# A 1/127 constant moved from a PSUM word to an SBUF word of its own, in the quantised feed-forward stage of a four-layer block

### Which function is being tuned?

```python
def act_quant(x):
    scale = 127.0 / jnp.clip(jnp.max(jnp.abs(x), axis=-1, keepdims=True), 1e-05)
    return jnp.clip(jnp.round(x * scale), -128, 127) / scale

def bit_linear(x, w):
    xq = x + jax.lax.stop_gradient(act_quant(x) - x)
    wq = w + jax.lax.stop_gradient(weight_quant(w) - w)
    return jnp.einsum('bsd,hd->bsh', xq, wq)

def _L0_ffn_ref(x, w1, conv_w, conv_b, w2):
    h = bit_linear(x, w1)
    h = depthwise_conv1d(h.transpose(0, 2, 1), conv_w, conv_b)
    h = h.transpose(0, 2, 1)
    h = jax.nn.silu(h)
    return bit_linear(h, w2)

x = x + jnp.tanh(g_xattn[0]) * _L0_xattn_ref(_layernorm(x, axis=-1), ctx_1024, ctx_1024)
x = x + jnp.tanh(g_ffn[0]) * _L0_ffn_ref(_layernorm(x, axis=-1), L0_ffn_w1, L0_ffn_conv_w, L0_ffn_conv_b, L0_ffn_w2)
x = x + jnp.tanh(g_xattn[1]) * _L1_xattn_ref(_layernorm(x, axis=-1), ctx_1024, ctx_1024, L1_xattn_Wq, L1_xattn_Wk, L1_xattn_Wv)
x = x + jnp.tanh(g_ffn[1]) * _L1_ffn_ref(_layernorm(x, axis=-1), ...)
```

### Which lines change?

A new SBUF tile `level` of 128 x 1 float32 (4 bytes per partition) is allocated after `out_back`. The single write of 1/127 during the preparation goes there and not into `magic[:, 1:2]`, and the two operations per group that multiply by 1/127 read it from there. `magic` is otherwise as it was. The tiles of the stage that are allocated after `level` may get other addresses; the number and order of instructions stay.

```diff
         out_back = sb("out_back", [P, 1])
+        level = sb("level", [P, 1])
...
                 then(nc.vector.memset(magic[:], MAGIC))
-                then(nc.vector.memset(magic[:, 1:2], 1.0 / 127.0))
+                then(nc.vector.memset(level[:], 1.0 / 127.0))
...
-                    nc.vector.scalar_tensor_tensor(out=peak_mid[:], in0=peak_mid[:], scalar=1e-5, in1=magic[:, 1:2].broadcast_to([P, GT]),
+                    nc.vector.scalar_tensor_tensor(out=peak_mid[:], in0=peak_mid[:], scalar=1e-5, in1=level[:, 0:1].broadcast_to([P, GT]),
                                                    op0=ALU.max, op1=ALU.mult).then_inc(mid_ok, 1)
...
-                    nc.vector.scalar_tensor_tensor(out=peak_in[:], in0=peak_in[:], scalar=1e-5, in1=magic[:, 1:2].broadcast_to([P, GT]),
+                    nc.vector.scalar_tensor_tensor(out=peak_in[:], in0=peak_in[:], scalar=1e-5, in1=level[:, 0:1].broadcast_to([P, GT]),
                                                    op0=ALU.max, op1=ALU.mult).then_inc(in_ok, 1)
```

### What does the profiler show before the change?

One profiled execution on the slowest core, in us unless ns is written; L12 is line 12 of the kernel. 1 busy time (PEld: TensorE's weight loads), 2 busy tenths in 40 slices (PEclk: granted clock), 3 DMA queues, 4 the chain that ended last, 5 costly groups with the idle time before them and its releaser, 6 DMA issues. The chain is left out here.

```text
span 1899.7 us, 52438 instructions
## 1 busy us (share of the span) xinstructions
PE 1595.9 (84%) x20058; PEld 1092.0 (57%) x20058; DVE 1567.1 (82%) x2986; ACT 1182.1 (62%) x1912; POOL 861.2 (45%) x930
## 2 busy tenths in 40 slices
PE   1899999646677667757999999996899999999998
PEld 0677777423444444435777777775566566565565
DVE  6899999757888888876888888886888888888885
ACT  1789999548878877725888888886332332333332
POOL 1455555316777777762333333332233333333332
PEclk9999999869999999978999999998899999999999
DMA  9100000100000000000002000000122221211211
GB/s 318 38 3 3 3 3 3 47 0 1 1 0 0 0 0 0 0 17 1 3 3 69 2 2 2 2 2 2 46 100 68 91 75 56 100 67 63 99 61 67
DMA packets 45470, 67.43 MB, mean 35 GB/s; under 512 B 6272, under 2 KB 36736, under 8 KB 45312
## 3 DMA queue, kind: packets, MB, share of 16 engines
q1 hardware_dynamic: 45024, 65.05, 10.2%
q10 hardware_dynamic: 288, 0.00, 0.0%
HBM read 56.39 MB, written 8.65 MB: 34 GB/s over the span
## 5 line engine op out<-in xcount | busy, mean ns | idle before, releaser
L638 ACT ACTIVATE a_exp<-a_score_t 128x1024 f32<-128x1024 f32 x256 | 262.5, 1025 | 83.1 <-PE a_score_t L448 82.3
L563 DVE TENSOR_REDUCE a_maxes<-a_score 128x8 f32<-128x1024 f32 x256 | 310.9, 1215 | 0.6 <-PE a_score L431 0.6
L1528 POOL TENSOR_TENSOR e_a_parts<-e_act,e_a_parts 128x512 f16<-128x512 f32 x128 | 153.3, 1197 | 332.3 <-ACT e_a_parts L1499 332.3
L1499 ACT ACTIVATE e_a_parts<-e_act 128x512 f16<-128x512 f32 x128 | 80.6, 630 | 313.7 <-DVE e_act L1331 308.9
L1076 POOL TENSOR_TENSOR b_hidden<-b_hidden,b_shifted 128x508 f32<-128x508 f32 x128 | 161.6, 1262 | 146.8 <-DVE b_hidden L929 146.8
L1213 PE MATMUL e_up_ps<-e_n_turned,e_up_t 128*128 128x512 f16 x768 | 187.9, 381 | 9.7 <-DVE e_act L1327 9.7
L1227 PE MATMUL e_out<-e_down_t,e_a_parts 128*128 128x256 f16 x1536 | 188.4, 273 | 0.8 <-POOL e_a_parts L1528 0.8
L1213 PE MATMUL e_gate<-e_n_turned,e_gate_t 128*128 128x512 f16 x768 | 187.9, 381 | 0.2 <-issue 0.2
L1227 PEld LDWEIGHTS e_out<-e_down_t,e_a_parts 128*128 128x128 f16 x1536 | 149.6, 98 | 39.0 <-POOL e_a_parts L1528 1.1
L1083 POOL TENSOR_TENSOR b_hidden<-b_hidden,b_scales 128x512 f32<-128x512 f32 x128 | 168.1, 1318 | 3.0 <-ACT b_scales L1058 3.0
L696 POOL TENSOR_TENSOR a_split<-ctx,a_split 128x256 f16<-128x256 f16 (+1 forms) x64 | 43.0, 671 | 268.6 <-ACT a_split L655 268.6
(11 more groups left out here) (204 smaller groups left out, 4020.8 us busy)
## 6 DMA issues: line engine op xcount, KB each, us to landing
ctx<-e_weights SPq DMA_DIRECT2D x64, 512.0 KB, 5.6
out<-x SPq DMA_DIRECT2D x16, 512.0 KB, 3.0
x<-in_x SPq DMA_DIRECT2D x3, 2048.0 KB, 16.9
ctx<-in_ctx SPq DMA_DIRECT2D x1, 4096.0 KB, 26.8
ctx<-in_ctx SPq DMA_DIRECT2D x1, 3072.0 KB, 16.5
b_raw<-in_L_ffn_w SPq DMA_DIRECT2D x2, 1024.0 KB, 7.1
x<-in_x SPq DMA_DIRECT2D x1, 1536.0 KB, 16.4
ctx<-in_ctx SPq DMA_DIRECT2D x1, 1024.0 KB, 13.4
```

What stands on the lines that cost most here:

```text
L563: nc.vector.tensor_reduce(maxes[:, p * PAIRS:(p + 1) * PAIRS], score[:, :].rearrange("p (h k) -> p h k", k=P), AX.X, ALU.max).then_inc(max ...
L638: nc.scalar.activation(exp32[:, u % 2, 2 * p:2 * p + 2, :], score_t[:, :].rearrange("p (g n) -> p g n", g=2), ACT.Exp, scale=DH ** -0.5 / ...
L1528: nc.gpsimd.tensor_tensor(a_parts[:, e % 4, 1, :], act3[:, e % 2, :], a_parts[:, e % 4, 0, :], ALU.subtract).then_inc(alo_ok, 1)
```

### How long did it take before?

| | |
|---|---|
| median of 3 runs | 1901.42 us (1897.2 to 1901.86) |
| profiled execution: its own time | 1901.42 us |
| profiled execution: span | 1899.7 us |
| PE matmul busy | 1595.9 us (84%) |
| VectorE (DVE) busy | 1567.1 us (82%) |
| ScalarE (ACT) busy | 1182.1 us (62%) |
| GpSimd (POOL) busy | 861.2 us (45%) |

### What did the forecast say?

Hand-overs between engines and VectorE's own work were taken to bound the feed-forward stage. The 32 changed operations, bounded by -0.9 and +0.8 us, summed to about -0.3 us; forecast 1901 us, range 1895.5 to 1907 us.

### Faster or slower?

Run time went up by 0.53%.

The changed kernel takes 1908.63 us (median of 6 runs, 1907.08 to 1913.4) against 1899.33 us (1897.2 to 1901.86) for the kernel before (median of 6 runs, the three of the table above among them). The ratio, worked out from all runs of both sides and so not quite the quotient of the medians, is 1.0053 with a 95% interval of 1.0037 to 1.0068: slower by half a per cent, some 7 to 13 us. The profiled execution took 1907.65 us with a span of 1905.9 us, 6.2 us more than the span before.

The account below looks back on a forecast made before the run.

Parts of the forecast that it names:

- In this stage no engine is full, hand-overs and VectorE's order decide: Feed-forward stage: only longer or shorter hand-overs or VectorE's own work reach the end; VectorE idles 24.4 us in 240.
- The all-SBUF form takes between 131 and 182 ns: L954 and L965, 32 short operations: 158 ns with one PSUM operand, claimed 131 to 182 ns all in SBUF.
- sum of about -0.3 us: Net effect claimed for the 32 operations, between bounds of -0.9 us and +0.8 us if every nanosecond reaches the end.
- The strongest way to a slower kernel is a hold by GpSimd, 32 x 0.6 us = 19 us, 1920 us: Both operations held up by GpSimd's traffic like L1001 (1445 ns against median 846); slower by over 0.3% got 0.06.
- the short neighbours: All-SBUF 128x4 operations near L954 and L965, means under 185 ns, taken as a sign against the GpSimd hold.
- Addresses of the later tiles get a small chance: Other tiles of the feed-forward stage may move by a few bytes; no size given, small chance on either side.

### Why was the prediction wrong?

The prediction said 1901 us, between 1895.5 and 1907, with 88% for no difference. The kernel takes 1908.63 us, 0.53% more than before (0.37 to 0.68).

**The main cause.** The token-scale operation (the peak of the hidden row, clipped and times 1/127) had one operand in PSUM and ran in 158 ns beside a GpSimd operation of 1.27 us. With both operands in SBUF it is held until that operation ends: mean 1084 ns, 16 times, which is 14.8 us more of VectorE's time, and about half of it reaches the end. With only this operation changed the kernel was slower by a ratio of 1.0042 (1.0026 to 1.0057), and with its other operand moved to PSUM in turn, the constant still in SBUF, the operation took 162 ns and the loss was gone (0.9992, 0.9979 to 1.0005).

**"In this stage no engine is full, hand-overs and VectorE's order decide": right.** TensorE, VectorE and ScalarE wait for each other in short stretches, and a VectorE delay of 1 us lengthened a group of 512 tokens by half of that.

**"The all-SBUF form takes between 131 and 182 ns": this is the step that failed.** The bound came from three neighbours on the same 128x4 shape with everything in SBUF, all in the input-scale chain. Two of them, the last products of the chain (131 and 162 ns), ran in a pause of GpSimd at all 16 places, where there is nothing to be held by. The third, the product of the peak with rstd (mean 182 ns), was already held in the kernel before, only not for long:

```profile
L963 DVE TENSOR_TENSOR b_peak_in<-b_peak_in,rstd x16: 161/178/271, 399.9 to 779.1; 128x4 f32<-128x4 f32 x16
...
415.87 1.27 POOL L1076 TENSOR_TENSOR b_hidden<-b_hidden,b_shifted 128x508 f32<-128x508 f32 x1 [0.44 <-DVE b_hidden L929]
416.88 0.27 DVE L963 TENSOR_TENSOR b_peak_in<-b_peak_in,rstd 128x4 f32<-128x4 f32 x1
...
487.57 1.27 POOL L1083 TENSOR_TENSOR b_hidden<-b_hidden,b_scales 128x512 f32<-128x512 f32 x1
488.68 0.18 DVE L963 TENSOR_TENSOR b_peak_in<-b_peak_in,rstd 128x4 f32<-128x4 f32 x1
```

The first line gives its shortest, median and longest time (161, 178 and 271 ns). At three places GpSimd was idle and it took 161 to 163 ns. At the other 13 it started when a GpSimd operation had 0.16 to 0.25 us to go and ended 16 to 22 ns behind it. So the 182 ns that were taken as the upper bound hold a short wait for GpSimd, and say nothing of what a long one costs. For the input-scale operation the estimate was right (162 ns). The token-scale operation is another place in the schedule, and the trace of the kernel before showed it. Its timeline there, at 491 us:

```profile
490.30 1.26 POOL L1076 TENSOR_TENSOR b_hidden<-b_hidden,b_shifted 128x508 f32<-128x508 f32 x1 [1.45 <-DVE b_hidden L929]
...
491.38 0.21 DVE L952 TENSOR_REDUCE b_peak_mid<-b_chunk_peaks 128x4 f32<-128x32 f32 x1
491.52 1.27 POOL L1083 TENSOR_TENSOR b_hidden<-b_hidden,b_scales 128x512 f32<-128x512 f32 x1
491.63 0.16 DVE L954 SCALAR_TENSOR_TENSOR b_peak_mid<-b_peak_mid,b_magic 128x4 f32<-128x4 f32 x1
...
491.82 0.18 DVE L957 RECIPROCAL b_scale_mid<-b_peak_mid 128x4 f32<-128x4 f32 x1
...
492.47 0.75 DVE L929 SCALAR_TENSOR_TENSOR b_hidden<-b_hid,b_taps,b_hidden 128x508 f32<-128x508 f32 x1 [0.47 <-ACT b_shifted L1038]
```

GpSimd has just begun when L954, the token-scale operation, starts, and the multiplication has 1.16 us to go. At all 16 places a GpSimd operation is running then, at 13 of them a tenth of a microsecond old; at the input-scale operation none is, 16 times out of 16. The unheld reciprocal beside it has one SBUF tensor and says nothing on an operation with two. The forecast's "sum of about -0.3 us" has no working either (its bounds, -0.9 and +0.8 us, lie around zero), but that is too small to matter.

**"The strongest way to a slower kernel is a hold by GpSimd, 32 x 0.6 us = 19 us, 1920 us": the mechanism was right, the weight and the price were not.** It got at most 6%, because the short neighbours seemed to speak against it, the held one among them. The price of 0.6 us was the difference of two held times: of the 16 roundings of the centred input only the first ran with GpSimd idle, in 694 ns, and the median of 846 and the longest of 1445 ns were both beside GpSimd operations. The hold comes 16 times, not 32; it costs a mean of 0.93 us, because at 13 places the operation starts a tenth of a microsecond behind GpSimd's; and about half of it falls into time in which VectorE had to wait anyway, 0.47 us before the convolution in the timeline above. The sum from the groups at full TensorE clock is 0.49 us for each (51.46 us for two before, 52.43 after), over 16 groups 7.8 us at most, less for the first and the last, whose holds are shorter. With the constant back in PSUM, an added reduction of 1.2 us at this place that reads only PSUM and that nothing holds lengthened groups to 26.17 to 26.24 us as the hold did (26.18 to 26.25, before mostly 25.68 to 25.78), and that kernel was slower by a ratio of 1.0035 (1.0019 to 1.005). So what is paid is VectorE's lost time; no sign of further harm to GpSimd was found (861.2 us busy before, 861.8 after).

**"Addresses of the later tiles get a small chance": they cost nothing that shows.** With the tile added and only the input-scale operation reading it, the ratio was 1.0005 (0.9996 to 1.0015).

**What stays open.** Part of the spread and perhaps of the loss comes with TensorE's clock. In this stage it falls from 2.4 to 1.2 GHz for short spells after TensorE has waited. Three stretches of the kernel before show one such spell: TensorE busy for 0.23 us of 1.8 at full clock, then busy all the time at half of it, then back at full clock (start and end in us, length; busy us and instructions of PE, PEld, DVE, ACT, POOL; granted clock):

```profile
551.40:553.20 1.80, 0.23 (x3) 0.06 (x1) 1.80 (x4) 1.72 (x3) 1.76 (x2) 1.00 0.00 0
553.80:556.80 3.00, 3.00 (x13) 1.84 (x11) 1.89 (x3) 1.87 (x4) 2.58 (x3) 0.50 0.00 0
557.40:560.40 3.00, 3.00 (x23) 2.02 (x20) 1.46 (x3) 2.48 (x7) 2.50 (x2) 1.00 0.00 0
```

Some groups with such a spell are longer by about 1.4 us: a group of the kernel before with a granted clock of 0.94 lasted 27.17 us, one after with 0.88 lasted 27.87 us. The number of these long groups doesn't separate the two profiled executions, each has five among the twelve from the fourth input-scale operation to the last. The twelve take 315.9 us before and 322.4 after: the seven short ones are longer by 0.45 us on average, the five long ones by 0.66, which is as much as the 6.2 us between the spans. Still, from 434 to 834 us the granted clock was 0.97 before and 0.93 after: after the change it also fell in five of the short groups, without making them longer (26.25 us at 0.93 and at 1.00). TensorE's busy time in the twelve groups, 218.3 us before and 227.5 after, goes with that. And executions differ in the number of long groups: three, five and eight of twelve in the profiled kernels without a delay on VectorE, four, five, seven and eight in those with one. No run held the clock fixed, so its share of the 7 to 9 us between the medians was not isolated.

The Trainium skill, "SBUF — State Buffer", section "Who interferes with whom", also states that `tensor_scalar` can enter a 2-port mode, and that VectorE in such a mode contends with GpSimd. The run in which the token-scale operation was a tensor_scalar with both numbers in the instruction agrees as far as it goes: the operation took a mean of 1089 ns, and the kernel was slower by a ratio of 1.0045 (1.0029 to 1.0061); no trace tells in which mode it ran.

### What carries over to other kernels?

Before an operand of a VectorE operation is moved from PSUM to SBUF, look in the timeline at what GpSimd does at that very place, each time the operation runs: with two SBUF tensors even four elements waited for the whole of GpSimd's running operation (158 ns became 1084 ns). A neighbour of the same shape is a fair price only if it runs beside the same work of the other engine, and its spread tells more than its mean: 161 to 271 ns on four elements was the sign that such operations are held. A constant that is kept in a PSUM bank can be what keeps an operation free of GpSimd. Of a delay of 0.96 us of VectorE in a group, 0.49 us were paid here even though no engine was full.

### What did the runs show of the hardware that was not expected?

- A tiny operation is held too. One on 128x4 with two SBUF tensors took up to 1185 ns beside a 1.27 us GpSimd operation and ended 16 to 19 ns behind it, while GpSimd's own duration stayed at 1.27 us.
- A float32 tensor_scalar with one SBUF tensor of four elements was held like the two-tensor form (median 1186 ns). The reciprocal on the same tile was not: in the kernel before it ran inside a GpSimd operation at all 16 places, in 177 to 179 ns.
- It goes the other way too: in the kernel before, where VectorE's 128x1024 tensor_scalar was running first (13 of 16 times), GpSimd's multiplication took 1719 to 1727 ns against a median of 1272.
